# The next step's K and V projection ahead of the first value product, and scores taken half by half of the keys

### What is the reference?

```
q = rope(rmsnorm(x @ Wq.T)); k = rope(rmsnorm(x @ Wk.T)); v = x @ Wv.T
k_all = concatenate([k_cache[pages], k]); v_all = concatenate([v_cache[pages], v])   # 512 + 128 keys
scores = where(valid, q @ k_all.T / sqrt(128), -1e30)
o = softmax(scores) @ v_all
y = o @ Wo.T
# then a feed-forward part and three more layers with gathered weights
```

### What was edited?

In `scores`, the loop over the two halves of the keys (0 to 319 and 320 to 639) is now the outer one and the loop over the three passes the inner one, and the first query head's wait for the current K stands between the halves. In `step`, the first value product of the step before now comes after the next step's K and V projection, ahead of the third turning of probabilities. The number of instructions of each kind is unchanged.

```diff
                 if h == 0:
                     wait(pe, z.qt_lo, n.count(1, 1))
                     wait(pe, z.kc_lo, n.count(1, 1))
-                    wait(pe, z.kn_lo, n.count(1, 1))
                 wait(pe, z.masked, n.count(4, h - 1))
-                for a, b in PAIRS:
-                    for half in range(2):
+                for half in range(2):
+                    if h == 0 and half == 1:
+                        wait(pe, z.kn_lo, n.count(1, 1))
+                    for a, b in PAIRS:
                         ins = pe.matmul(S[:, h % 2, half, 0:HALF], qT[:, a, h * P:(h + 1) * P],
                                         kT[:, b, half * HALF:(half + 1) * HALF],
                                         start=(a == 0 and b == 0), stop=(a == 1))
...
                     turn_probs(n0, 1, cur)
                     if n.k == STEPS:
                         fold(0)
-                    values(n0, 0)
                 if nxt:
                     wait(pe, z.q_copy, n.count(1, 2))
                     if b1 == 0:
...
                     product(M[:, 0:2 * P], lambda a, k: xT[:, a, k, b1 * P:(b1 + 1) * P], lambda a, k: wkv[:, a, k, :], KC)\
                         .then_inc(z.kv_proj, 1)
                 if prev:
+                    values(n0, 0)
                     turn_probs(n0, 2, cur)
                     values(n0, 1)
                 if cur:
```

### What does the profiler show before the change?

How to read it: one execution, slowest core, us unless ns; L and a number is a source line. 1 busy time by engine, 2 the same in 40 slices (tenths; PEclk the granted TensorE clock), 3 DMA queues, 4 the chain that set the end, 5 groups by cost and what they waited for, 6 DMA issues and landing times.

```text
span 1502.8 us, 24249 instructions
## 1 busy us (share of the span) xinstructions
PE 1421.4 (95%) x8130; PEld 1202.7 (80%) x8130; DVE 1156.4 (77%) x2776; ACT 953.2 (63%) x2344; POOL 649.6 (43%) x725
## 2 busy tenths in 40 slices
PE   4899999999999999999999999999899898999997
PEld 4688888888888888888888888888777665788875
DVE  7878777888787778778878887788799666777742
ACT  5777777777777777777777777777666433232210
POOL 5544454645464536544654455464432132242210
PEclk9999999999999999999999999999999999999997
DMA  4310210111120102011211021011002252112000
GB/s 145 130 33 29 71 57 29 57 44 63 33 74 30 56 29 71 29 57 34 73 57 36 29 71 57 29 57 31 27 29 99 68 203 75 43 43 71 15 14 15
DMA packets 25500, 83.09 MB, mean 55 GB/s; under 512 B 7184, under 2 KB 8080, under 8 KB 21152
## 3 DMA queue, kind: packets, MB, share of 16 engines
q0 software_dynamic: 13600, 42.48, 8.9%
q1 hardware_dynamic: 11152, 38.90, 7.4%
q10 hardware_dynamic: 624, 0.15, 0.0%
HBM read 79.41 MB, written 2.10 MB: 54 GB/s over the span
## 4 chain that ended last, share of the span: by engine, by line
PE 73%; DVE 17%; issue 4%; ACT 3%; POOL 2%; DMA 0%; DVEq 0%; SPq 0%; POOLq 0%; ACTq 0%
PE M L1559 17%; PE O L1613 14%; PE S L1578 11%; PE M L1813 10%; PE S L1559 7%; PE T L1600 5%; DVE prob L1082 4%; DVE pT L1072 4%; PE T L1901 2%; PE T L1890 1%; PE S L1566 1%; PE T L1559 1%; POOL kv_raw L544 1%; PE T L1619 1%; PE T L1566 1%
## 5 line engine op out<-in xcount | busy, mean ns | idle before, releaser
L544 POOL DMA_INDIRECT kv_raw<-in_kv,rows x256 | 280.5, 1096 | 125.7 <-issue 63.3
L1082 DVE CUSTOM_DVE_ANT_0 prob<-S,mask,rms 128x640 f32<-128x640 f32 x256 | 225.6, 882 | 140.2 <-PE S L1578 138.4
L1578 PE MATMUL S<-kT,qT 128*128 128x320 f32 x1536 | 277.1, 316 | 6.0 <-DVE kT L1411 4.2
L1578 PEld LDWEIGHTS S<-kT,qT 128*128 128x128 f32 x1536 | 236.5, 189 | 42.6 <-issue 30.9
L697 ACT ACTIVATE pT<-T 128x512 fp32r<-128x512 f32 x320 | 188.6, 590 | 123.9 <-PE T L1600 123.3
L611 POOL TENSOR_TENSOR vc<-kv_raw,vc 128x512 fp32r<-128x512 f32 x64 | 82.4, 1287 | 390.6 <-ACT vc L869 390.6
L1613 PE MATMUL O<-pT,vc 128*128 128x512 f32 x768 | 242.1, 423 | 3.5 <-DVE pT L1072 3.0
L1072 DVE TENSOR_TENSOR pT<-T,pT 128x512 fp32r<-128x512 f32 x320 | 220.7, 690 | 28.7 <-ACT pT L697 27.2
L722 ACT ACTIVATE prob<-prob,nbias 128x640 f32<-128x640 f32 x256 | 211.8, 828 | 22.9 <-DVE nbias L1082 15.9
L1813 PE MATMUL M<-wq,xT 128*128 128x512 f32 x768 | 205.0, 414 | 17.8 <-DVE wq L1013 12.7
L1600 PE MATMUL T<-ident,prob 128*128 128x128 f32 x1280 | 192.7, 273 | 2.1 <-DVE prob L1096 2.1
(11 more groups left out here) (291 smaller groups left out, 2361.0 us busy)
## 6 DMA issues: line engine op xcount, KB each, us to landing
wq_raw<-in_wq SPq DMA_DIRECT2D x8, 1024.0 KB, 4.8
wo_raw<-in_wo SPq DMA_DIRECT2D x8, 1024.0 KB, 4.9
wkv_raw<-in_wkv SPq DMA_DIRECT2D x8, 512.0 KB, 3.3
kv_raw<-in_kv,rows POOLq DMA_INDIRECT x256, 3.0
w_raw<-in_w SPq DMA_DIRECT2D x2, 1024.0 KB, 6.4
res<-in_x SPq DMA_DIRECT2D x8, 256.0 KB, 3.1
we_raw<-in_we SPq DMA_DIRECT2D x2, 1024.0 KB, 7.6
out_x<-osb SPq DMA_DIRECT2D x8, 256.0 KB, 2.6
```

Source lines behind the costliest of these rows:

```text
L544: pool.indirect_dma_start(kv_raw[:, n.par, t, :], None, io["kv"], bass.IndirectOffsetOnAxis(ap=rows[:, n.c, t:t + 1], axis=0))\
L1082: dve.tensor_tensor_reduce(prob[:, n.par, h, :].rearrange("p (a k) -> p a k", a=2), S[:, h % 2, :, 0:HALF], mask[:, n.c, :].rearrange("p ( ...
L1578: ins = pe.matmul(S[:, h % 2, half, 0:HALF], qT[:, a, h * P:(h + 1) * P], kT[:, b, half * HALF:(half + 1) * HALF], start=(a == 0 and b == ...
```

### What were the times without the change?

| what | before |
| --- | --- |
| time, median of 3 runs | 1501.78 us (1501.39 to 1502.65) |
| the profiled execution's own time | 1504.56 us |
| its span | 1502.8 us |
| TensorE matmul busy | 1421.4 us (95%) |
| TensorE weight loads busy | 1202.7 us (80%) |
| VectorE busy | 1156.4 us (77%) |
| ScalarE busy | 953.2 us (63%) |
| GpSimd busy | 649.6 us (43%) |
| mean granted clock of TensorE | 0.983 |

### Did it help?

Change in run time: -2.5%.

The kernel takes 1465.75 us (median of 4 runs, 1462.35 to 1466.38) where it took 1502.22 us (median of 4 runs; the 1501.78 us further up is the median of the first three): a ratio of 0.9752, 95% interval 0.9738 to 0.9766.

A forecast was written before the change was run, and what follows sets the result against it. The prediction took TensorE, following its own program order, to bound the attention loop. From 1501.8 us it subtracted 20, 12 and 4 us for filled or covered waits, giving 1466 us, range 1457 to 1482.

The forecast's parts named there:

- The stand before the first value product: Before each step's first value product: 0.33 us idle, to be filled by the K and V projection; 62 steps save 20 us.
- The wait for the current K: Before each step's first scores: 0.19 us wait, to be covered by three matmuls on cached keys; 62 steps save 12 us.
- The order of the halves: In the scores: three matmuls in a row accumulating in one bank were claimed to cost nothing.
- The way to a slower kernel: Scores' 1536 matmuls, no longer alternating banks, take 25 ns more each, 38 us; with a new wait 1508 us; slower 0.04.
- Longer stands: Long waits at head changes before first value product and scores: projection fills part, later waits take some back; 4 us saved.

### Why was the prediction right on the time, and where a step of it was wrong?

The main cause of the measured outcome: in nearly every step TensorE, which follows its own program order, stood still twice for results of ScalarE and VectorE: 0.34 us before the first value product and 0.19 us before the first scores. The change puts matmuls whose data is ready into both stands. An ordinary step went from 17.74 to 17.12 us, and the kernel from 1502.22 to 1465.75 us, against a forecast of 1466 us in a range of 1457 to 1482.

- **The stand before the first value product, forecast 62 × 0.33 = 20 us: right.** With the product alone moved behind the K and V projection the kernel took 1481.76 us, 21 us less, and the step 17.40 us, 0.34 less. With only a quarter of the projection ahead of the product it took 1481.7 us: a filler of 0.44 us does the same as one of 1.5 us, since the stand was 0.34 us.
- **The wait for the current K, forecast 62 × 0.19 = 12 us: right in kind, too small.** With the scores alone changed the kernel took 1484.45 us, 18 us less. The missing part is a term that the sum did not have: the group of six matmuls behind the wait went from 0.96 to 0.88 us, and its first weight load now starts 0.23 us ahead of its matmul instead of 0.03. 62 × (0.19 + 0.08) = 17 us. In the seven steps of the last head counted here this change gave nothing; it only made the stand before the first value product longer. In the very last step the first scores start 1.0 us sooner.
- **The order of the halves, forecast free: right.** With the loops swapped and the wait left in front the kernel took 1503.22 us beside 1502.69, ratio 1.0005 (0.9995 to 1.0015). The way to a slower kernel, 25 ns more for each of 1536 matmuls because three in a row go into one bank, did not show; the 25 ns had come from no measurement.
- **Longer stands, forecast 4 us beyond the ordinary: this step failed.** They were said to lie at head changes, with the projection filling part of them and later waits taking some back. The long stands before the first value product, 11.4 us in seven waits, all lie within the last head and none at the head changes before it. Of the 4.2 us before the scores, 1.41 us did stand right behind a head change, in the first step of the second head, and 1.88 us in the very last step; with the later wait the scores start 1.0 us sooner in both. VectorE prepares a later weight there ahead of the work that the value product needs, and in the longest stand, 4.80 us, it had itself waited 3.58 us for GpSimd. These seven steps lost 3.2 us (3.3 with the value product alone moved, nothing with the scores alone changed), less than seven ordinary steps at 0.61. In one of them the stand before the product was 2.07 us and the projection took it down to 0.99, but the next two value products then waited 0.17 and 0.37 us for the same chain of VectorE, which they had not done before. Over all 20 steps that were not ordinary the loss was 11.5 us, 0.58 each, against 0.61 in the 42 ordinary ones: nothing beyond the ordinary was left.
- So the total of 1466 was hit partly by luck, by two errors of about 4 to 5 us that cancel: the term of the long stands was nothing, and the shorter group of scores (62 × 0.08 = 5 us) was not in the sum.

The parts add up nearly: 21 us and 18 us alone, 36.5 us together; from the second to the last turning of K in the loop 22.4 and 16.2 us alone, 37.2 together. The 1.4 us between the sum of the latter and the whole was not taken further. The spans of the two profiled executions differ by 42.3 us, and 5.1 of it lies outside those 62 steps, nearly all behind the last turning of K. A part of that belongs to the change: with the scores changed the first scores behind this turning start 1.0 us sooner (1.18 us after it and not 2.18), and 25 us behind it the work is 2.4 us ahead, in the full change and with the scores alone changed. The rest comes later, in code that the change does not touch, and there executions differ even with the scores' wait as before: the time from the last turning to the end was 338.0 us before the change, 335.6 with the loops swapped and the wait left in front, and 332.7 after the change. So the medians are the better measure of the whole.

### What carries over to other kernels?

When TensorE bounds a loop and runs in program order, look for the same short stand in every step, even where the matmul row looks 95% busy: compare the distances between starts, and look at the idle time ahead of the weight loads. Put ready work just long enough into the stand (0.44 us of matmuls did as well as 1.5 us), and place a wait ahead of the first instruction that needs it and not at the head of its group; here the group's first weight load then also ran under the work before it. Ask what the engine waited for does just before: where it works on the scores that come earlier, the gain stays (the ordinary steps), and where it is busy with something else or waits itself, as VectorE in the last head, much of the gain is lost at the next place that needs it.

### What was not expected of the hardware?

A group of matmuls whose weight load has no lead takes longer to the next start, 0.08 us here, without an idle time of the matmul row showing it. The lead is also missing behind a short group, without any wait: behind the turning of four 128x128 blocks the K and V projection's load starts 0.02 us ahead of its matmul and the projection takes 1.52 us to the next start (670.62 to 672.14); behind a value product before the change it took 1.43 us. In exchange the value product, now behind the projection with 0.12 us of lead instead of 0.01, takes 0.70 us to the next start (672.14 to 672.84), where it took 0.80. So the reordering itself came out even, and only the stand counts.

The clock after a long stand did not change with the order. These are stretches of the kernel before, in the last head: the stand of 4.80 us and the work behind it (busy us and count of each engine, then the granted clock).

```profile
1069.10:1073.90 4.80, 0.06 (x1) 0.00 (x0) 3.90 (x12) 0.56 (x1) 3.35 (x5) 0.80 0.14 38
1073.96:1078.80 4.84, 4.84 (x20) 4.56 (x20) 3.47 (x8) 2.76 (x13) 1.09 (x2) 0.50 0.21 67
```

And of the kernel after, where the projection had cut the same stand to 3.92 us:

```profile
1035.50:1039.40 3.90, 0.02 (x1) 0.00 (x0) 3.51 (x12) 0.58 (x1) 2.73 (x3) 0.85 0.17 53
1039.44:1045.00 5.56, 5.56 (x18) 4.83 (x19) 4.06 (x9) 4.83 (x19) 2.35 (x4) 0.50 0.17 57
```

In both TensorE was granted half its clock (1.2 of 2.4 GHz) behind the stand, and the first value product took 1.65 us there instead of about 0.96. With the value product alone moved the stand was 3.40 us, and the granted clock behind it was 0.50 as well. Neither shortening kept the clock at its upper level.
